# Dummy products around the group means, statistics aggregated in two steps, block 15's moments split over the chain, last origin rows issued by ScalarE

## The chip, the cores and the metric

One Trainium2 chip, all 8 cores, no exchange between them: each core computes one image of the batch. A core has TensorE (PE; PEld is its weight load), VectorE (DVE), ScalarE (ACT), GpSimd (POOL) and SyncE (SP), each with its own instruction queue run in order, and 16 DMA engines. The metric is the device time of the slowest core, in microseconds.

## What is computed

x is (8, 128, 128, 128) in f32, one image of 128 channels and 16384 pixels per core. Two layers, each added to its input:

```python
x = x + L0_conv(gn(x), w_qkv, w_out, b_out)   # linear attention, 4 heads of 32
x = x + L1_conv(gn(x), weight)                # 3x3 convolution, padding 1
# gn: 32 groups of 4 channels, mean and variance over the group and all pixels
# L0: k = softmax(wk x) over pixels; context = k v^T per head; out = w_out (context^T q) + b_out
```

The first layer is linear in x once the context is known, so it is one 128x128 matrix A per image. The kernel folds A and the second normalisation into the weights of the convolution. It needs the mean and variance of the first layer's output, and gets them from the matrix of second moments of x (the "covariance" bank).

## The kernel before

The pixels are cut into 16 blocks of 1024 (8 rows). Stages, in the order in which TensorE runs them:

**Load and head.** SP issues the 17 loads of x (block 15 in two halves), then `gmat`, `b_sb` and `wk_raw` (all three count on `weights_loaded`), then the first turned blocks of x and the other weights. As blocks 0 to 12 come in, TensorE turns them (`head_turn`, L356), ScalarE copies them out in rounded form, VectorE or GpSimd forms the rest (low part), and `head_moments` (L365, L368) sums the products of pixels into `cov_ps`. A split block costs one product of 256 columns in rounded type per 128 pixels, a whole block a full-precision product of 128 columns, which is two instructions. VectorE takes `bn_stats` of every half block (L784), 32 records of 6 numbers.

**Group means.** `bn_aggr` (L792) makes channel mean and variance out of the records; TensorE averages the means over the groups (L388), VectorE forms `var_in` (L798), TensorE averages it (L390), and while it sums the moments of block 11 (L368) VectorE, GpSimd (power, L1057) and ScalarE (L664) make the scaled key weights `wk_now`.

**Keys and Gram.** TensorE's loop over 16 blocks: key products (L400, two halves), turning of the exponentials (L412), Gram product (L427). VectorE takes the running maximum (L813), adds the Gram of the block before (`add_gram`, L823) and works off a list of jobs for the convolution's points; ScalarE does the exponential (L623) and empties the turned blocks (`evict`, L633).

**Tail of the moments.** Blocks 13 to 15 come from the turned copy of x. Block 15 is summed whole (`whole_tail`, L436): half ahead of the last Gram product, half behind it. Blocks 13 and 14 are split: ScalarE rounds them (L692) once the loop is over, VectorE takes the low parts (`split_low`, L902) behind `add_gram(14)`, and the 16 products (`split_tail`, L445) are dealt over the first three links of the chain, 5, 4 and 7.

**Chain.** Six small products, each waiting for VectorE (`fold`) and VectorE for it (L481 to L496). `second` (L925) needs the finished moments (`cov_done`) at link 3. `keep_clock` (L374) issues full-precision products of 128 columns whose result nobody reads, here and at the start of the kernel.

**Convolution.** 9 pieces of 6 units, 9 products each (L555, L556, L561), from about 123 us to 230 us; VectorE, ScalarE and GpSimd make windows and outputs beside it, SP stores each piece. The last piece is stored in three parts (L341 to L343): rows 1 and 2 after `spread`, row 0 after `origin_added`, row 3 after `edge_added`; the last two signals come from the last two additions on VectorE (L1020).

Of the kernel before, what the change touches and what calls it, by code (L numbers as in the profile page):

```python
# [15 lines left out]
CH, HEIGHT, WIDTH = 128, 128, 128  # L16
# [19 lines left out]
SPLIT_TAIL = (BLOCKS - 3, BLOCKS - 2)  # L36
WHOLE_TAIL = BLOCKS - 1

TAIL_LINKS = ((0, 5), (5, 9), (9, 16))
# [14 lines left out]
HEAD_PLACE = 1  # L54

# [36 lines left out]
WARM_FIRST, WARM_TURN, WARM_LINK, WARM_CHAIN = 12, 3, 3, 4  # L92

# [14 lines left out]
def build(nc, x, x_turned, w_key, w_value, w_query, w_out, b_out, w_top, w_middle, w_bottom, identity, group_mean, head_mask, out):  # L108
# [3 lines left out]
    with ctx:  # L112
# [9 lines left out]
        def placed(name, shape, offset, dt=f32):  # L122
# [57 lines left out]
        x_stats = sb("x_stats", [CH, 2 * BLOCKS * 6])  # L180
        moments = sb("moments", [CH, 2])
# [17 lines left out]
        cov_ps = psum[:, 7, 0:2 * CH]  # L199
        mat_ps, vec_ps, cols_ps, rows_ps = (psum[:, bank, 0:CH] for bank in range(4))  # L200
# [7 lines left out]
            head_turned head_high head_copied head_low_dve head_low_pool head_summed lows_taken tail_high tail_low cov_done weights_step weights_made stats_done moments_ready mean_done mean_taken dev_ready var_in_ready var_done  # L208
# [6 lines left out]
         head_turned, head_high, head_copied, head_low_dve, head_low_pool, head_summed, lows_taken, tail_high, tail_low, cov_done, weights_step, weights_made, stats_done, moments_ready, mean_done, mean_taken, dev_ready, var_in_ready, var_done,  # L215
# [94 lines left out]
        def _(sp):  # L310
# [30 lines left out]
            for made, part in ((spread, slice(1, 3)), (origin_added, slice(0, 1)), (edge_added, slice(3, 4))):  # L341
                sp.wait_ge(made, LAST_PIECE + 1)
                sp.dma_start(rows_of(t)[:, quads, part], stage_of(LAST_PIECE)[:, :, part]).then_inc(last_stored, 16)  # L343
# [5 lines left out]
        def _(pe):  # L349
# [30 lines left out]
            for b in range(HEAD_BLOCKS):  # L380
# [3 lines left out]
                for summed in MOMENTS_AFTER.get(b, ()):  # L384
                    head_moments(summed)
            pe.wait_ge(weights_loaded, 16 * 3)
            pe.wait_ge(moments_ready, 1)
            pe.matmul(stat_ps[:, 0:1], gmat[:, :], moments[:, 0:1], start=True, stop=True).then_inc(mean_done, 1)  # L388
            pe.wait_ge(var_in_ready, 1)
            pe.matmul(stat_ps[:, 1:2], gmat[:, :], var_in[:, :], start=True, stop=True).then_inc(var_done, 1)  # L390
            head_moments(HEAD_BLOCKS - 2)

# [37 lines left out]
            def whole_tail(h):  # L430
                b = WHOLE_TAIL

                pe.wait_ge(turned_loaded[b % TURNED], 16 * (b // TURNED + 1))
                for i in range(SUB):
                    pixels = xt[:, b % TURNED, SUB * h + i, 1:GRAM]
                    pe.matmul(cov_ps[:, 0:CH], pixels, pixels, start=False, stop=False)  # L436

# [736 lines left out]
```

## Time and profile before

| | before |
|---|---|
| median of 2 runs (lowest to highest) | 236.46 us (236.12 to 236.81) |
| the profiled execution, its own time | 236.37 us |
| its span on the slowest core (core 6) | 233.8 us |
| spans of the eight cores | 230.4 to 233.8 us |
| busy: PE, DVE, ACT, POOL | 225.0, 188.3, 118.0, 89.0 us |

The span runs from the first to the last instruction of a core. A page of the profile has the busy time of each engine and a chain that ended last, followed back from the last instruction to what released it. Rows of the timeline read: start, length, engine, line, operation, output and input with their sizes, number of instructions merged, and in brackets the idle time of the engine before them with what ended it. Granted clock 1.00 is 2.4 GHz, 0.50 is 1.2 GHz. Ends of matmuls are modelled.

### The profile page before, as it was taken

How to read it: one execution, taken by the hardware profiler on the slowest of the kernel's cores; microseconds unless marked ns; L12 is line 12 of the kernel's file. 1: busy time of each engine (PE TensorE's matmuls, PEld its weight loads, DVE VectorE, ACT ScalarE, POOL GpSimd, SP SyncE). 2: the span in 40 equal slices, each digit the busy share in tenths (PEclk: the TensorE clock that was granted, in tenths of full speed). 3: DMA queues.
4: the chain of work that ended last, by engine and by line, in shares of the span. 5: the costliest groups of instructions: out<-in, count | busy, mean ns of one | idle time of the engine just before them, and what ended most of it. 6: DMA issues, size and time to landing. Idle time of an engine off the chain costs nothing.

```text
span 233.8 us, 3543 instructions; the slowest of 8 cores (230.4 to 233.8 us)
## 1 busy us (share of the span) xinstructions
PE 225.0 (96%) x1328; PEld 187.8 (80%) x1328; DVE 188.3 (81%) x263; ACT 118.0 (50%) x200; POOL 89.0 (38%) x55
## 2 busy tenths in 40 slices
PE   8799987999999999999999999999999999999993
PEld 8699985578778778779998877878787877778993
DVE  0698962899989989985559878899999999996554
ACT  2377780456766548848157354836462634231221
POOL 1079995100000000000429990699999930000000
PEclk9999997999999999999999999999999999999999
DMA  5999996023253242250000000403104040422422
GB/s 146 266 313 334 310 326 197 0 81 102 93 164 110 90 175 99 90 170 14 1 0 3 0 0 1 182 0 135 46 0 182 0 179 0 179 91 93 179 90 90
DMA packets 8320, 26.50 MB, mean 113 GB/s; under 512 B 1008, under 2 KB 3056, under 8 KB 7408
## 3 DMA queue, kind: packets, MB, share of 16 engines
q1 hardware_dynamic: 8160, 26.22, 32.7%
q8 instruction: 10, 0.16, 0.3%
q10 hardware_dynamic: 144, 0.07, 0.1%
q14 instruction: 6, 0.05, 0.1%
HBM read 17.89 MB, written 8.39 MB: 112 GB/s over the span
## 4 chain that ended last, share of the span: by engine, by line
PE 81%; DMA 9%; SPq 4%; issue 2%; DVE 2%; POOL 0%; DVEq 0%; ACT 0%; POOLq 0%; ACTq 0%
PE psum L555 15%; PE psum L561 15%; PE psum L556 15%; PE psum L427 12%; PE psum L400 12%; DMA x_all<-in_x 9%; PE psum L412 6%; SPq L312 4%; PE psum L368 1%; DVE x_stats L784 1%; PE psum L516 1%; PE psum L445 1%; PE psum L436 1%; PE psum L530 1%; PE psum L519 1%
## 5 line engine op out<-in xcount | busy, mean ns | idle before, releaser
L555 PE MATMUL psum<-win_hi,wc_hi 128*128 128x512 f32 (+1 forms) x162 | 60.2, 378 | 0.0
L556 PE MATMUL psum<-win_lo,wc_hi 128*128 128x512 f32 (+1 forms) x162 | 59.3, 372 | 0.0
L561 PE MATMUL psum<-win_hi,wc_lo 128*128 128x512 f32 (+1 forms) x162 | 42.8, 372 | 0.0
L874 DVE TENSOR_TENSOR win_lo<-points,win_hi 128x1024 fp32r<-128x1024 f32 x24 | 38.2, 1597 | 1.9 <-ACT win_hi L646 1.3
L556 PEld LDWEIGHTS psum<-win_lo,wc_hi 128*128 128x128 f32 x162 | 30.6, 189 | 6.1
L555 PEld LDWEIGHTS psum<-win_hi,wc_hi 128*128 128x128 f32 x162 | 30.5, 188 | 6.1 <-issue 0.2
L1074 POOL TENSOR_TENSOR pool_sums<-x_all 128x1024 f32<-128x1024 f32 x4 | 10.4, 2608 | 64.2 <-issue 53.9
L561 PEld LDWEIGHTS psum<-win_hi,wc_lo 128*128 128x128 f32 x162 | 28.9, 189 | 6.0
L646 ACT ACTIVATE win_hi<-points 128x1024 fp32r<-128x1024 f32 x24 | 25.3, 1058 | 16.4 <-PE psum L561 16.4
L427 PE MATMUL psum<-space 128*128 128x129 f32 x256 | 31.2, 274 | 0.0
L400 PE MATMUL psum<-x_all,wk_now 128*128 128x512 f32 x64 | 30.4, 601 | 0.0
L427 PEld LDWEIGHTS psum<-space 128*128 128x128 f32 x256 | 29.9, 191 | 0.0
L633 ACT ACTIVATE space<-psum 128x512 f32<-128x512 f32 x32 | 17.4, 594 | 22.6 <-PE psum L412 22.6
L813 DVE TENSOR_SCALAR_CACHE_REDUCE space<-psum,neg_max 128x1024 f32<-128x1024 f32 x16 | 20.5, 1283 | 9.3 <-PE psum L400 9.2
L784 DVE BATCH_NORM_STATS2 x_stats<-x_all 128x6 f32<-128x512 f32 x32 | 19.8, 679 | 9.5 <-DMA x_all<-in_x 9.5
L412 PEld LDWEIGHTS psum<-ident,space 128*128 128x128 f32 x128 | 14.7, 141 | 8.1 <-issue 6.9
L623 ACT ACTIVATE space<-psum,neg_max 128x1024 f32<-128x1024 f32 x16 | 17.9, 1118 | 5.0 <-DVE space L813 5.0
L400 PEld LDWEIGHTS psum<-x_all,wk_now 128*128 128x128 f32 x64 | 11.3, 195 | 8.4 <-issue 8.4
L412 PE MATMUL psum<-ident,space 128*128 128x128 f32 x128 | 16.8, 274 | 0.1
L1009 DVE TENSOR_TENSOR stage<-stage,far_sum 128x1024 f32<-128x1024 f32 (+1 forms) x9 | 15.4, 1713 | 0.0
L1096 POOL TENSOR_TENSOR points<-points,x_all 128x1024 f32<-128x1024 f32 x4 | 10.6, 2642 | 10.5 <-ACT points L593 9.2
L1008 DVE SCALAR_TENSOR_TENSOR stage<-far_sum,stage 128x1024 f32<-128x1024 f32 (+1 forms) x9 | 14.3, 1592 | 0.1
(156 smaller groups left out, 343.8 us busy)
## 6 DMA issues: line engine op xcount, KB each, us to landing
space<-in_x_turned SPq DMA_DIRECT2D x16, 516.0 KB, 3.2
x_all<-in_x SPq DMA_DIRECT2D x15, 512.0 KB, 14.1
out<-stage SPq DMA_DIRECT2D x7, 1024.0 KB, 3.9
x_all<-in_x SPq DMA_DIRECT2D x2, 256.0 KB, 20.6
out<-stage SPq DMA_DIRECT2D x1, 512.0 KB, 2.6
out<-stage SPq DMA_DIRECT2D x1, 256.0 KB, 2.2
out<-stage SPq DMA_DIRECT2D x2, 128.0 KB, 2.2
base<-in_w_top SPq DMA_DIRECT2D x1, 192.0 KB, 11.4
```

What stands on the lines that cost most here:

```text
L400: last = pe.matmul(place, wk_now[:, :], block_of(b)[:, half], start=True, stop=True)
L412: last = pe.transpose(et_banks[h][:, i * 128:(i + 1) * 128], e_block[:, b % 2, at:at + 128], ident[:, :])
L427: last = pe.matmul(gram_ps, et[:, b % 2, n, :], xt[:, b % TURNED, n, :], start=(n == 0), stop=(n == 2 * SUB - 1))
L555: pe.matmul(place, wc_hi[:, i, w], hi, start=(c == 0), stop=False)
L556: pe.matmul(place, wc_hi[:, i, w], lo, start=False, stop=False)
L561: last = pe.matmul(place, wc_lo[:, i, w], win_hi[t % 2][:, i, quads, dx:dx + WIDTH], start=False, stop=(c == KSIZE - 1))
L623: act.activation(e_block[:, b % 2, :], key_ps[b % 2], ACT.Exp, bias=neg_max[:, b + 1:b + 2], scale=-1.0).then_inc(exp_ready, 1)
L633: act.activation(et[:, b % 2, SUB * h:SUB * (h + 1), :], et_banks[h].rearrange("n (s c) -> n s c", c=CH), ACT.Identity).then_inc(et_ready, 1)
L646: act.activation(inner(pair_of(win_hi[t % 2], pair)), pair_of(points_of(t), pair), ACT.Identity).then_inc(win_hi_ready, 1)
L784: last = dve.bn_stats(x_stats[:, 6 * j:6 * j + 6], block_of(b)[:, h * HALF:(h + 1) * HALF])
L813: dve.tensor_scalar(e_block[:, b % 2, :], key_ps[b % 2], 1.0, neg_max[:, b:b + 1], ALU.mult, ALU.min, accum_out=neg_max[:, b + 1:b + 2]).t ...
L874: dve.tensor_tensor(lo, pair_of(points_of(t), pair), hi.bitcast(f32), ALU.subtract).then_inc(win_lo_ready, 1)
```

## The change

Four things are edited.

1. Dummy products on TensorE into bank 0 (`warm_ps`): two when the last half of block 14 has its statistics and one when the first half of block 15 has them (`late_stats`), two behind the mean product, three behind the moments of block 11, ahead of the keys.
2. After block 12's statistics VectorE aggregates the first 26 records, and writes the result as one record in the place of the 26th (count, mean, count times variance, for both halves: six instructions of one column). The last aggregation reads from there: 7 records.
3. Block 15 is split like 13 and 14, `whole_tail` is gone. The 24 products are dealt: 4 ahead of the last Gram product, 5 behind it, then 5, 4 and 6 over the links. ScalarE's rounded parts move into its loop, behind the evictions and the exponential of blocks 13, 14 and 15. VectorE's low parts: two ahead of `add_gram(14)`, the third behind it.
4. The store of row 0 of the last piece is issued by ScalarE at its end, no longer by SP between the other two.

```diff
@@ -33,10 +33,10 @@
 TAIL_BLOCKS = 3
-SPLIT_TAIL = (BLOCKS - 3, BLOCKS - 2)
-WHOLE_TAIL = BLOCKS - 1
-TAIL_LINKS = ((0, 5), (5, 9), (9, 16))
+SPLIT_TAIL = tuple(range(BLOCKS - TAIL_BLOCKS, BLOCKS))
+TAIL_BEFORE, TAIL_AFTER = (0, 4), (4, 9)
+TAIL_LINKS = ((9, 14), (14, 18), (18, 24))
@@ -54,6 +54,9 @@
 HEAD_PLACE = 1
+STATS_EARLY = 13
 TILE_ROWS = 16
 TILES = HEIGHT // TILE_ROWS
@@ -90,6 +93,7 @@
 WARM_FIRST, WARM_TURN, WARM_LINK, WARM_CHAIN = 12, 3, 3, 4
+WARM_STATS, WARM_MEAN, WARM_KEYS = (2, 1), 2, 3
 WEIGHTS_AFTER = (3, 4, 5)
@@ -178,6 +182,7 @@
             "wk_raw", "wk_now", "wv_sb", "wq_raw", "wq_now", "wo_sb", "ident", "gmat", "mask"))
         x_stats = sb("x_stats", [CH, 2 * BLOCKS * 6])
+        early_stats = sb("early_stats", [CH, 6])
         moments = sb("moments", [CH, 2])
         means = sb("means", [CH, 2])
@@ -197,6 +202,7 @@
         head_ps = [psum[:, 2 * n:2 * n + 2, :].rearrange("n b (s c) -> n (b s) c", c=CH) for n in range(HEAD_PAIRS)]
         cov_ps = psum[:, 7, 0:2 * CH]
+        warm_ps = psum[:, 0, 0:CH]
         mat_ps, vec_ps, cols_ps, rows_ps = (psum[:, bank, 0:CH] for bank in range(4))
         form_ps = psum[:, 6, 0:CH]
...
@@ -338,7 +344,7 @@
                 sp.dma_start(rows_of(t)[:, quads], stage_of(p)).then_inc(stored[t % 2] if t + 1 < TILES else last_stored, 16)
             t, quads = PIECES[LAST_PIECE]
-            for made, part in ((spread, slice(1, 3)), (origin_added, slice(0, 1)), (edge_added, slice(3, 4))):
+            for made, part in ((spread, slice(1, 3)), (edge_added, slice(3, 4))):
                 sp.wait_ge(made, LAST_PIECE + 1)
                 sp.dma_start(rows_of(t)[:, quads, part], stage_of(LAST_PIECE)[:, :, part]).then_inc(last_stored, 16)
@@ -383,12 +389,18 @@
                 for summed in MOMENTS_AFTER.get(b, ()):
                     head_moments(summed)
+            pe.wait_ge(*head_freed(HEAD_BLOCKS - HEAD_PAIRS))
+            for n, times in enumerate(WARM_STATS):
+                pe.wait_ge(late_stats, n + 1)
+                keep_clock(times, ident[:, :], warm_ps)
             pe.wait_ge(weights_loaded, 16 * 3)
             pe.wait_ge(moments_ready, 1)
             pe.matmul(stat_ps[:, 0:1], gmat[:, :], moments[:, 0:1], start=True, stop=True).then_inc(mean_done, 1)
+            keep_clock(WARM_MEAN, ident[:, :], warm_ps)
             pe.wait_ge(var_in_ready, 1)
             pe.matmul(stat_ps[:, 1:2], gmat[:, :], var_in[:, :], start=True, stop=True).then_inc(var_done, 1)
             head_moments(HEAD_BLOCKS - 2)
+            keep_clock(WARM_KEYS, ident[:, :], warm_ps)
             def key(b):
                 if b >= 2:
@@ -427,23 +439,15 @@
                         last = pe.matmul(gram_ps, et[:, b % 2, n, :], xt[:, b % TURNED, n, :], start=(n == 0), stop=(n == 2 * SUB - 1))
                 last.then_inc(gram_done, 1)
-            def whole_tail(h):
-                b = WHOLE_TAIL
-                pe.wait_ge(turned_loaded[b % TURNED], 16 * (b // TURNED + 1))
-                for i in range(SUB):
-                    pixels = xt[:, b % TURNED, SUB * h + i, 1:GRAM]
-                    pe.matmul(cov_ps[:, 0:CH], pixels, pixels, start=False, stop=False)
-            def split_tail(link):
-                for at in range(*TAIL_LINKS[link]):
+            def split_tail(begin, end):
+                for at in range(begin, end):
                     n, i = divmod(at, 2 * SUB)
                     if i == 0:
                     parts = tail_parts[:, n, i, :]
                     last = pe.matmul(cov_ps, parts[:, 0:CH], parts, start=False, stop=(at + 1 == TAIL_LINKS[-1][1]))
-                if link + 1 == len(TAIL_LINKS):
+                if end == TAIL_LINKS[-1][1]:
                     last.then_inc(cov_done, 1)
             for b in range(2):
@@ -463,9 +467,9 @@
                     pe.wait_ge(query_scaled, 1)
                     pe.transpose(query_ps, wq_raw[:, :], ident[:, :]).then_inc(query_turned, 1)
-            whole_tail(0)
+            split_tail(*TAIL_BEFORE)
             gram_product(BLOCKS - 1)
-            whole_tail(1)
+            split_tail(*TAIL_AFTER)
             for place in (cols_ps, rows_ps):
                 pe.matmul(place, ident[:, :], ident[:, :], start=True, stop=False)
@@ -499,7 +503,7 @@
                 chain(n)
                 if n < len(TAIL_LINKS):
-                    split_tail(n)
+                    split_tail(*TAIL_LINKS[n])
                 if n in WARM_LINKS:
                     keep_clock(WARM_LINK, ident[:, :], et_banks[1][:, 0:CH] if n < CHAIN - 2 else cov_ps[:, 0:CH])
@@ -656,6 +660,12 @@
                         last = act.activation(tap_ident[:, u, :], ident[:, :], ACT.Identity, scale=TAPS[u][1])
                 last.then_inc(weights_made, 1)
+            def tail_high_part(n):
+                b = SPLIT_TAIL[n]
+                rows_used(act, 2 * WINDOW + 2 * BLOCK * n, 2 * BLOCK)
+                act.wait_ge(turned_loaded[b % TURNED], 16 * (b // TURNED + 1))
+                act.activation(tail_parts[:, n, :, 0:CH], xt[:, b % TURNED, :, 1:GRAM], ACT.Identity).then_inc(tail_high, 1)
             act.wait_ge(weights_loaded, 16 * 3)
             act.activation(wk_raw[:, :], wk_raw[:, :], ACT.Identity, scale=-1.0).then_inc(wk_negated, 1)
@@ -678,6 +688,8 @@
                 if b in WEIGHTS_AFTER:
                     finish_weights(WEIGHTS_AFTER.index(b))
+                if b in SPLIT_TAIL:
+                    tail_high_part(SPLIT_TAIL.index(b))
             def beside_pair(place):
                 for n, beside in enumerate(SCALED_BESIDE):
@@ -685,11 +697,6 @@
                         scale_points(POOL_EARLY + n, beside.index(place))
-            act.wait_ge(key_done, BLOCKS)
-            rows_used(act, 2 * WINDOW, 2 * WINDOW)
-            for n, b in enumerate(SPLIT_TAIL):
-                act.wait_ge(turned_loaded[b % TURNED], 16 * (b // TURNED + 1))
-                act.activation(tail_parts[:, n, :, 0:CH], xt[:, b % TURNED, :, 1:GRAM], ACT.Identity).then_inc(tail_high, 1)
             beside_pair(-1)
             def with_edges(dst, src, table):
@@ -770,6 +777,10 @@
                 if ahead:
                     high(t + 2, 2)
+            t, quads = PIECES[LAST_PIECE]
+            act.wait_ge(origin_added, LAST_PIECE + 1)
+            act.dma_start(rows_of(t)[:, quads, 0:1], stage_of(LAST_PIECE)[:, :, 0:1]).then_inc(last_stored, 16)
         @block.vector
         def _(dve):
@@ -777,19 +788,35 @@
                 dve.wait_ge(signal, value)
+            def fold_early_stats():
+                count = STATS_EARLY * BLOCK // 2
+                dve.wait_ge(stats_done, 1)
+                then(early_done, 1, dve.bn_aggr(early_stats[:, 1:3], x_stats[:, 0:6 * 2 * STATS_EARLY]))
+                record = x_stats[:, 6 * (2 * STATS_EARLY - 1):6 * 2 * STATS_EARLY]
+                for half in range(2):
+                    dve.memset(record[:, 3 * half:3 * half + 1], float(count))
+                    dve.tensor_copy(record[:, 3 * half + 1:3 * half + 2], early_stats[:, 1:2])
+                    last = dve.tensor_scalar(record[:, 3 * half + 2:3 * half + 3], early_stats[:, 2:3], float(count), None, ALU.mult)
+                last.then_inc(stats_done, 1)
             for b in range(BLOCKS):
                 for h in range(2):
                     dve.wait_ge(x_loaded[b + h if b == BLOCKS - 1 else b], 16)
                     last = dve.bn_stats(x_stats[:, 6 * j:6 * j + 6], block_of(b)[:, h * HALF:(h + 1) * HALF])
+                    if 0 <= 2 * BLOCKS - 2 - j < len(WARM_STATS):
+                        last.then_inc(late_stats, 1)
+                if b == STATS_EARLY - 1:
+                    last.then_inc(stats_done, 1)
+                    fold_early_stats()
                 if b in DVE_LOWS_AFTER:
                     turned = DVE_LOWS[DVE_LOWS_AFTER.index(b)]
                     dve.tensor_tensor(head_part(turned, 1), head_bank(turned), head_part(turned, 0).bitcast(f32), ALU.subtract).then_inc(head_low_dve, 1)
             last.then_inc(stats_done, 1)
-            dve.wait_ge(stats_done, 1)
-            then(moments_ready, 1, dve.bn_aggr(moments[:, :], x_stats[:, :]))
+            dve.wait_ge(stats_done, 3)
+            then(moments_ready, 1, dve.bn_aggr(moments[:, :], x_stats[:, 6 * (2 * STATS_EARLY - 1):]))
             dve.wait_ge(mean_done, 1)
             group = stat_ps[:, 0:1]
@@ -886,6 +913,12 @@
             for _ in range(FIRST_JOBS):
                 next_job()
+            def split_low(n):
+                b = SPLIT_TAIL[n]
+                dve.wait_ge(tail_high, n + 1)
+                high, low = (tail_parts[:, n, :, part * CH:(part + 1) * CH] for part in range(2))
+                dve.tensor_tensor(low, xt[:, b % TURNED, :, 1:GRAM], high.bitcast(f32), ALU.subtract).then_inc(tail_low, 1)
             for b in range(BLOCKS):
                 if b >= 2:
@@ -895,15 +928,11 @@
                 for _ in range(DVE_JOBS[b]):
                     next_job()
-            def split_low(n):
-                b = SPLIT_TAIL[n]
-                dve.wait_ge(tail_high, n + 1)
-                high, low = (tail_parts[:, n, :, part * CH:(part + 1) * CH] for part in range(2))
-                dve.tensor_tensor(low, xt[:, b % TURNED, :, 1:GRAM], high.bitcast(f32), ALU.subtract).then_inc(tail_low, 1)
+            for n in range(TAIL_BLOCKS - 1):
+                split_low(n)
             add_gram(BLOCKS - 2)
-            for n in range(len(SPLIT_TAIL)):
-                split_low(n)
+            split_low(TAIL_BLOCKS - 1)
             add_gram(BLOCKS - 1)
             def fold(n):
```

## Rows read from the trace of the kernel before

**Rows 1.** The page, chain that ended last: shares of the span by engine.
```profile
PE 81%; DMA 9%; SPq 4%; issue 2%; DVE 2%; POOL 0%; DVEq 0%; ACT 0%; POOLq 0%; ACTq 0%
```
**Rows 2.** Table of cores: first to last instruction, mean granted clock of TensorE.
```profile
core 3: 233.6 us, clock 0.990
...
core 5: 231.2 us, clock 0.999
core 6: 233.8 us, clock 0.993
core 7: 232.1 us, clock 0.990
```
**Rows 3.** Stretches of core 6: length, busy PE, PEld, DVE, ACT, POOL, PEclk, DMA, GB/s.
```profile
34.40:36.90 2.50, 0.35 (x2) 0.30 (x2) 1.85 (x5) 0.27 (x2) 0.84 (x1) 1.00 1.00 310
36.90:40.40 3.50, 3.31 (x12) 2.79 (x13) 0.48 (x4) 0.40 (x1) 2.45 (x2) 0.51 0.52 172
```
**Rows 4.** Timeline of core 6, statistics to keys: start, us, what, [idle before, releaser].
```profile
29.69 1.29 DVE L784 BATCH_NORM_STATS2 x_stats<-x_all 128x6 f32<-128x512 f32 x2 [0.33 <-DMA x_all<-in_x]
...
32.43 2.47 DVE L784 BATCH_NORM_STATS2 x_stats<-x_all 128x6 f32<-128x512 f32 x4 [1.45 <-DMA x_all<-in_x]
...
34.37 0.30 ACT L661 ACTIVATE wk_raw<-wk_raw 128x128 f32<-128x128 f32 x1
34.94 1.02 DVE L792 BATCH_NORM_AGGREGATE moments<-x_stats 128x2 f32<-128x192 f32 x1
...
36.10 0.35 PE L388 MATMUL psum<-moments,gmat 128*128 128x1 f32 x2 [1.75 <-DVE moments L792]
...
36.65 0.15 DVE L796 COPY means<-psum 128x1 f32<-128x1 f32 x1
...
39.39 4.07 PE L400 MATMUL psum<-x_all,wk_now 128*128 128x512 f32 x8
```
**Rows 5.** Timeline of core 5, means to keys.
```profile
34.38 0.38 PE L388 MATMUL psum<-moments,gmat 128*128 128x1 f32 x2 [0.21 <-DMA wk_raw<-in_w_key]
...
35.40 0.38 PE L390 MATMUL psum<-var_in,gmat 128*128 128x1 f32 x2 [0.63 <-DVE var_in L798]
...
37.19 3.67 PE L400 MATMUL psum<-x_all,wk_now 128*128 128x512 f32 x8 [0.36 <-ACT wk_now L664]
```
**Rows 6.** Timeline of core 7, the mean product.
```profile
33.64 0.38 PE L388 MATMUL psum<-moments,gmat 128*128 128x1 f32 x2 [0.58 <-DMA wk_raw<-in_w_key]
```
**Rows 7.** Timeline of core 3, weight load of the mean product, and the keys.
```profile
35.37 0.30 PEld L388 LDWEIGHTS psum<-moments,gmat 128*128 128x128 f32 x2 [1.12 <-DMA wk_raw<-in_w_key]
...
38.17 5.19 PE L400 MATMUL psum<-x_all,wk_now 128*128 128x512 f32 x8 [0.35 <-ACT wk_now L664]
```
**Rows 8.** Timeline of core 6, the tail of the moments and the chain's first links.
```profile
107.91 1.09 ACT L633 ACTIVATE space<-psum 128x512 f32<-128x512 f32 x2 [0.62 <-PE psum L412]
...
108.88 2.00 ACT L692 ACTIVATE tail_parts<-space 128x1024 fp32r<-128x1024 f32 x2
...
109.87 1.05 PE L436 MATMUL psum<-space 128*128 128x128 f32 x8
110.08 0.35 DVE L823 SCALAR_TENSOR_TENSOR gram<-gram,alpha,psum 128x129 f32<-128x129 f32 x1 [2.55 <-PE psum L427]
110.34 2.35 DVE L902 TENSOR_TENSOR tail_parts<-space,tail_parts 128x1024 fp32r<-128x1024 f32 x2
...
110.77 1.95 PE L427 MATMUL psum<-space 128*128 128x129 f32 x16
...
113.92 0.83 PE L445 MATMUL psum<-tail_parts 128*128 128x256 f32 x5
...
115.79 1.07 PE L445 MATMUL psum<-tail_parts 128*128 128x256 f32 x7
```
**Rows 9.** Timeline of core 6, the end.
```profile
230.17 1.44 SPq L343 DMA_DIRECT2D out<-stage  x3
230.24 0.75 DVE L1020 TENSOR_TENSOR stage<-stage,psum 128x256 f32<-128x256 f32 x2
```

## What is predicted, and why

> **What bounds the kernel now.** I read the page first, then the table of cores, then the clock by stretch, and only then single instructions. The page's chain that ended last is TensorE for 81% of the span [rows 1]; what is left is the load of x at the start, waits of a few tenths, and the last stores. So a microsecond only counts if it lies where TensorE waits, or where it runs slowly. The table of cores [rows 2] says where to look: core 6 is slowest with 233.8 us, core 3 has 233.6, core 5 only 231.2, and the mean granted clock is 0.999 on core 5 against 0.990 to 0.993 on cores 3, 6 and 7. The clock by stretch on core 6 [rows 3] finds the loss in one place: full before 36.90, 0.51 between 36.90 and 40.40, full again behind it. That is 2.4 GHz, 1.2 GHz, 2.4 GHz. Before it fell, TensorE had been busy for 0.35 us out of 2.50.
>
> That stretch is the turn from the statistics to the first key products. The timeline of core 6 [rows 4] shows it: the last four statistics instructions start at 32.43, the aggregation of all 32 records (L792) takes 1.02 us, TensorE forms the group means at 36.10 after 1.75 us of idleness, and the keys run from 39.39 for 4.07 us. Core 5 does the same work at full clock [rows 5]: means at 34.38, keys at 37.19, 3.67 us. Behind the keys every core needs about the same time to its end: core 6 from 43.46 to 233.8, core 5 from 40.86 to 231.2, both 190.3 us [rows 2, 4, 5]. A gain ahead of the keys' end is therefore a gain at the end, core by core, and the slowest core is what is timed.
>
> **The change, part by part.** The sum is made for core 6 against its own execution, 236.37 us (span 233.8 and 2.57 around it); the median of the runs, 236.46, is 0.09 above that.
>
> *Statistics in two steps.* The last aggregation reads 7 records instead of 32, 42 numbers instead of 192. The 1.02 us of L792 shrink in proportion to 0.22; the shortest vector instruction near it takes 0.15 (L796) [rows 4], and a start-up of that size on top of the proportional part of the rest gives 0.34. I take 0.30, a gain of 0.72, with 0.15 as the other end (0.87). It reaches TensorE only if the small weights, for which the mean product also waits, are there. On core 6 they are: ScalarE's first step on the key weights, behind the same loads, runs at 34.37, and the new means would come at 36.10 - 0.72 = 35.38 [rows 4]. On cores 5 and 7 the mean product was released by that very load [rows 5, 6], so there the step gains nothing. On core 3 the weight load of the mean product names it too [rows 7]; I count nothing there.
>
> What is added for it: one aggregation of 156 numbers (0.83 by proportion), six column instructions of at most 0.15, and two waits of VectorE on itself, each at most the 0.14 between the end of L792 (35.96) and TensorE's start. That is 1.5 to 2.0 us behind block 12's statistics. On core 6 the cover is the idle time before blocks 13 and 14, 0.33 + 1.45 = 1.78 us [rows 4]; so the cost is 0, at worst 0.2. Where that cover is gone and the weights are early, a core would lose up to 2.0 - 0.72 = 1.3; the statistics of blocks 13 to 15 are what would be late. Core 5, which waits only 0.21 us for its weights, is nearest to that [rows 5], but its 231.2 leaves it 0.8 under the 232.0 that comes out for core 6 below.
>
> *Dummy products.* A dummy is a full-precision product of 128 columns, two instructions. Eight such instructions of block 15's moments fill 0.90 us from 109.87 to 110.77 [rows 8], so a dummy costs 0.22 us. Three sit ahead of the means (0.67), two behind them (0.45, in a wait of 0.63 on core 5), three ahead of the keys (0.67). The first five lie in idle time; the third of them needs the first half of block 15, half a block before the aggregation. The last three stand before the keys in order: the idle time there is 0.36 us on core 5 [rows 5], so they could cost 0.31. As the ends of matmuls are modelled with their drain, the queue really comes free earlier; I take 0.15, with 0 and 0.31 as the ends.
>
> What they buy depends on whether the clock stays. In core 5's idle stretches, 0.21 + 0.63 + 0.36 = 1.20 us, the clock held; on core 7, with 0.58 before the means and otherwise the same, it fell (mean 0.990) [rows 2, 5, 6]. With the dummies core 6 keeps some 0.6 us ahead of the means and 0.2 behind them, under core 5's sum. So I take the full clock: means to keys 39.39 - 36.10 = 3.29 becomes core 5's 2.81, a gain of 0.48, and the keys' 4.07 become 3.67, a gain of 0.40 [rows 4, 5].
>
> The Trainium skill ("TensorE: Matmul & The Clock Gate", What's actually happening) says that the gate judges recent activity in a window that runs freely and does not start with the kernel. By that rule a gap of one size may cost the clock in one execution and not in another, which is the first rival below.
>
> *Block 15's moments split.* Sixteen full-precision instructions go (2 x 0.90 us) and eight split products come: seven take 1.07 us and five 0.83, so 0.12 each, 0.96 together [rows 8]. TensorE has 0.84 us less to do, but these products were fillers. Ahead of the last Gram product the filler shrinks from 0.90 to four products, 0.48, and ends at 110.35. That product then waits for VectorE's addition of the Gram before it, 110.08 + 0.35, plus the 0.14 seen above: 110.57 instead of 110.77, a gain of 0.20. Behind it the chain waits for VectorE, which moves along. In the links 5, 4 and 7 products become 5, 4 and 6: another 0.12 in the last one. I take 0.32; the ends are 0, and 0.84 if every removed instruction were on the path.
>
> This rests on two covers. ScalarE's second rounded part now runs ahead of the last evictions: 1.0 us (half of L692's 2.00) in an idle time of 0.62, so they end at 109.4 instead of 109.0, over a microsecond before the product that needs them. VectorE's first two low parts run ahead of the addition: 2.35 us (L902) in an idle time of 2.55 [rows 8]. That leaves 0.2. If the second rounded part were late by more, each tenth would delay the addition, the Gram product and the chain alike. The third low part has the Gram product's 1.95 us as its cover.
>
> *The origin rows.* The three last issues on SP take 1.44 us from 230.17, and the last starts at about 231.1; the edge product it needs ends at 230.24 + 0.75 = 230.99 [rows 9]. The issue moved to ScalarE, which is idle by then, was thus almost wholly beside a wait: at most 0.1 to gain. The same bytes go to the same memory. I take 0.
>
> The Trainium skill ("Trainium Kernel Development and Optimization", Key Constraints) says that issuing from several engines saves only the sequencer's issue time. By it one issue, a third of the 1.44 us or nearly half a microsecond, would be gained; the row gives at most 0.1.
>
> *Sum for core 6:* -0.72 - 0.48 + 0.15 - 0.40 - 0.32 = -1.77, that is 236.37 - 1.77 = 234.6 us. Core 3 loses its half-clock time in the keys, 5.19 to 3.67 [rows 5, 7], pays 0.15 and gains 0.32: 233.6 - 1.69 = 231.9, just below core 6's 232.0. The gain does not hang on one core.
>
> **Rivals.** *The clock falls anyway* on the core that ends last, since the idle time still left meets the wrong moment. For: core 7 fell with only 0.37 us more idle than core 5. Against: what is left is under core 5's. Then only the statistics and the tail count, and the dummies cost up to 0.31: 236.37 - 0.72 + 0.31 - 0.32 = 235.6.
>
> *The statistics step brings nothing*, because the weights land later on the slowest core, as on cores 5 and 7, or the early fold eats it. Then 236.37 - 0.48 + 0.15 - 0.40 - 0.32 = 235.3. If the tail gave nothing either, 235.6.
>
> *Slower than before: the clock falls in the chain.* From 110 on TensorE has 0.84 us less work, and in the links it already waits for VectorE at every step. If that brought the clock down there, the price at the length seen on core 6, 3.5 us at half clock, would be 1.75 us if TensorE is the bound, which just cancels the gain; it decides from 3.6 us of such time on. Lasting to the first convolutions, twice that length, it would give 234.6 + 3.5 = 238.1. Against it: core 6's mean clock of 0.993 is used up by the one fall known (0.49 x 3.5 / 233.8 = 0.007) [rows 2, 3], so none happens there now, and only some 0.5 us of idle time is added, in pieces.
>
> **How the numbers follow.** Forecast 0.62; clock falls anyway 0.17; statistics bring nothing 0.15; slower through the chain 0.04; the rest, no change at all, 0.02. The upper end, 235.7, takes in the first two rivals. The lower comes from the far bounds: 0.87 for the statistics, no cost of dummies, 0.84 in the tail and 0.1 at the end give 2.7 us, so 233.7. A measurement of this kernel can tell about 2% from no change, here 4.7 us. No case reaches that on the fast side, and a fall of the clock in the chain only if it lasted: faster 0.02, same 0.97, slower 0.01.
>
> **What would show it.** Right: granted clock of 1.00 from 34 to 44 on nearly all cores, keys of about 3.7 us, an aggregation of some 0.3 us, the mean product released by the weights on most cores, 190.0 us from the end of the second keys to the end. Wrong: a stretch near 0.5 around 37, an aggregation over 0.5, block 14's statistics starting after the fold rather than after the load, a wait of TensorE for VectorE before the last Gram product longer than 0.3, or a clock under 1.00 between 110 and 126. If the keys start more than 3.1 us after the means at full clock, the dummies are dearer than I took them.

## The result, and the profile after

The changed kernel takes 233.67 us (median of 11 runs, 233.26 to 235.89) against 236.73 (236.12 to 237.83, 10 runs) beside it: ratio 0.9885, 95% interval 0.9854 to 0.9916. That is the lower end of the predicted range, 233.7 to 235.7: the gain is 2.7 us by the ratio, where 1.8 was forecast. The profiled execution took 233.27 us, with a span of 231.4 and 1.87 around it. Against the execution of before that is -3.10: -2.4 in the span and -0.70 outside it. Executions with a whole die slowed, or over 1.5% above the fastest of their kernel, are left out of the ratios: two of e12's twelve, and three of 29 of the kernel before in the set of e5, e6, e8 and e10.

The table of cores of the changed kernel; before, six of the eight showed a fall of the clock between 34 and 44 us.

```profile
core 3: 230.7 us, clock 1.000
core 4: 231.3 us, clock 1.000
core 5: 229.6 us, clock 1.000
core 6: 230.1 us, clock 0.999
core 7: 231.4 us, clock 0.998
```

Cores 3, 6 and 7 stood at 0.990 to 0.993 before [rows 2]. The stretches of core 7, the slowest now, in the columns of [rows 3]:

```profile
34.00:36.00 2.00, 1.67 (x13) 1.29 (x12) 1.08 (x7) 0.31 (x1) 0.86 (x1) 1.00 0.97 316
36.00:38.00 2.00, 2.00 (x17) 1.95 (x17) 0.16 (x1) 0.41 (x1) 1.54 (x2) 1.00 0.96 329
38.00:42.00 4.00, 4.00 (x15) 2.14 (x14) 2.25 (x4) 1.00 (x1) 2.56 (x2) 1.00 0.31 104
```

The granted clock (third figure from the end) is 1.00 throughout, where core 6 had 0.51 over 3.5 us; TensorE is busy 1.67 of 2 us where it was 0.35 of 2.5. The timeline of the same core shows what fills it, from the fold of the early records to the keys:

```profile
29.28 0.86 DVE L794 BATCH_NORM_AGGREGATE early_stats<-x_stats 128x2 f32<-128x156 f32 x1
...
30.39 0.14 DVE L799 TENSOR_SCALAR x_stats<-early_stats 128x1 f32<-128x1 f32 x1
30.45 3.65 DVE L806 BATCH_NORM_STATS2 x_stats<-x_all 128x6 f32<-128x512 f32 x6
...
33.71 0.83 PE L380 MATMUL psum<-ident 128*128 128x128 f32 x6
34.13 0.34 DVE L819 BATCH_NORM_AGGREGATE moments<-x_stats 128x2 f32<-128x42 f32 x1
34.78 0.38 PE L398 MATMUL psum<-moments,gmat 128*128 128x1 f32 x2 [0.25 <-DMA wk_raw<-in_w_key]
35.03 0.69 PE L380 MATMUL psum<-ident 128*128 128x128 f32 x4
...
35.80 0.38 PE L401 MATMUL psum<-var_in,gmat 128*128 128x1 f32 x2
36.05 1.21 PE L374 MATMUL psum<-head_parts 128*128 128x256 f32 x8
...
37.09 0.83 PE L380 MATMUL psum<-ident 128*128 128x128 f32 x6
37.75 3.60 PE L412 MATMUL psum<-x_all,wk_now 128*128 128x512 f32 x8
```

The fold takes 1.2 us (29.28 to 30.45), the last aggregation 0.34. From means to keys it is 2.97 us and the keys take 3.60; core 5 at full clock had 2.81 and 3.67 [rows 5]. The only idle time of TensorE left is 0.25 us, ended by the weights. But the six statistics instructions behind the fold (30.45) start as the fold ends, with no wait for a load: block 13 had landed by then, and it was the fold that held them up. That is so on six of the eight cores; cores 1 and 5 wait for a load of x only ahead of the last one (1.49 and 0.32 us).

The tail of the moments on core 7, where core 6 had [rows 8]:

```profile
105.51 2.35 DVE L920 TENSOR_TENSOR tail_parts<-space,tail_parts 128x1024 fp32r<-128x1024 f32 x2
106.16 1.95 PE L439 MATMUL psum<-space 128*128 128x129 f32 x16
...
107.86 0.71 PE L449 MATMUL psum<-tail_parts 128*128 128x256 f32 x4
108.14 0.35 DVE L850 SCALAR_TENSOR_TENSOR gram<-gram,alpha,psum 128x129 f32<-128x129 f32 x1 [0.28 <-PE psum L439]
...
108.60 2.02 PE L439 MATMUL psum<-space 128*128 128x129 f32 x16
...
113.54 0.96 PE L449 MATMUL psum<-tail_parts 128*128 128x256 f32 x6
```

The last Gram product waits for VectorE's addition (108.14 + 0.35, then 108.60), as foreseen. From the end of the second keys (41.35) to the end of the span it is 190.05 us, on most other cores 189.9, against 190.3 before. The end of core 7:

```profile
227.83 1.23 SPq L349 DMA_DIRECT2D out<-stage  x2
227.91 0.75 DVE L1049 TENSOR_TENSOR stage<-stage,psum 128x256 f32<-128x256 f32 x2
228.36 0.40 ACTq L782 DMA_DIRECT2D out<-stage  x1
```

From the end of that VectorE row to the end of the span it is 2.74 us, before 2.81 [rows 9]: the store's new engine brings at most 0.07.

### The profile page after: what moved, and what is told of

It is laid out like the page before. It is cut to its first block, busy times and chain, and to the rows that moved or that the text cites. A ratio compares the mean times of both kernels' runs of the same rounds, so it can differ in the third digit from the quotient of the medians.

```text
span 231.4 us, 3570 instructions; the slowest of 8 cores (229.6 to 231.4 us)
## 1 busy us (share of the span) xinstructions
PE 224.6 (97%) x1336; PEld 187.3 (81%) x1336; DVE 189.9 (82%) x271; ACT 119.2 (52%) x201; POOL 89.0 (38%) x55
## 4 chain that ended last, share of the span: by engine, by line
PE 53%; issue 25%; POOL 1%; ACT 1%; DVEq 0%; DVE 0%; POOLq 0%; ACTq 0%
PE psum L559 15%; PE psum L565 15%; PE psum L560 15%; PE psum L439 2%; PE psum L412 2%; PE psum L424 1%; POOL pool_sums L1103 1%; PE psum L520 1%; PE psum L534 1%; PE psum L523 1%; ACT space L627 0%; PE psum L521 0%; POOL rstd L1159 0%; ACT space L637 0%; DVEq L116 0%
## 5 line engine op out<-in xcount | busy, mean ns | idle before, releaser
L412 PE MATMUL psum<-x_all,wk_now 128*128 128x512 f32 x64 | 29.9, 592 | 0.0
```

The costliest lines, as they stand in the source:

```text
L412: last = pe.matmul(place, wk_now[:, :], block_of(b)[:, half], start=True, stop=True)
```

## The experiments

Each kernel ran beside the kernel before on the same chip, in sets on several chips; the ratio is always against the kernel before in the same set, and is not simply that of the two medians. So a difference of medians between two rows of different sets also holds what the chips differ by. "Around" is the time less the slowest core's span. "Falls" counts the cores, of eight in the profiled execution, with a granted clock under 0.9 in a stretch between 34 and 44 us. "Packet" is told below. Times are medians.

| kernel | time us | ratio (95%) | slowest span | around | falls | packet |
|---|---|---|---|---|---|---|
| before, 29 runs of the first set | 236.47 | | 233.80 | 2.63 | 6 | behind |
| changed kernel | 233.67 | 0.9885 (0.9854 to 0.9916) | 231.80 | 1.85 | 0 | ahead |
| e1: without dummies | 236.18 | 0.9985 (0.9963 to 1.0008) | 234.35 | 1.81 | 3 | amid |
| e2: one aggregation | 233.93 | 0.9921 (0.9892 to 0.9949) | 232.05 | 1.86 | 1 | ahead |
| e3: row 0 stored by SP | 233.34 | 0.9883 (0.9848 to 0.9917) | 231.45 | 1.89 | 0 | ahead |
| e4: before, row 0 by ScalarE | 236.36 | 0.9992 (0.9974 to 1.0011) | 233.75 | 2.58 | 4 | behind |
| e5: old tail | 234.15 | 0.9901 (0.9871 to 0.9931) | 232.40 | 1.75 | 0 | ahead |
| e6: before, new tail | 237.35 | 1.0017 (0.9989 to 1.0044) | 235.55 | 1.78 | 4 | amid |
| e7: before, dummies | 234.47 | 0.9912 (0.9878 to 0.9946) | 232.70 | 1.79 | 1 | ahead |
| e8: means wait for `gmat` alone | 234.21 | 0.9890 (0.9858 to 0.9923) | 232.35 | 1.89 | 0 | ahead |
| e9: no dummies ahead of the keys | 235.25 | 0.9930 (0.9904 to 0.9956) | 233.45 | 1.78 | 0 | amid |
| e10: before, 4 more dummies at the start | 235.68 | 0.9954 (0.9930 to 0.9978) | 233.80 | 1.88 | 3 | ahead |
| e11: eleven dummies | 234.17 | 0.9884 (0.9853 to 0.9916) | 232.35 | 1.88 | 0 | ahead |

e12 follows in the text. The order here is that of the argument.

### The store: e3, e4

Row 0's store back to SP, and ScalarE's store alone on the kernel before.

> The changed kernel with the last origin rows issued by SyncE again, between the two others. Theory A (as forecast, the issue lay beside a wait): the span grows by 0.1 us at most, what lies around the span stays at 1.87 us, 233.7 to 233.8 us. Rival B (the 0.7 us that the changed kernel lost outside its span come from this store): the time around the span is 2.5 to 2.6 us, 234.3 to 234.4 us.

> The kernel before with only the last origin rows issued by ScalarE. Theory A: no change, 236.6 to 236.7 us, with 2.57 us around the span. Rival B (the store explains the 0.7 us outside the span): about 1.87 us around the span, 0.6 to 0.8 us less, 235.9 to 236.1 us.

Ratios 0.9883 against 0.9885, and 0.9992: nothing, in the span or around it (2.58 against 2.63).

### The time around the span: e10, e12

The store being out, 0.7 us around the span needed another cause. The record of DMA packets has one of a queue that brings instructions. The question is when its last packet comes. Core 6 of the kernel before, from the end of its span (233.8) on, queue, packets, MB, share:

```profile
core 6 of [0, 1, 2, 3, 4, 5, 6, 7], span 233.8 us
...
q8 instruction: 1, 0.02, 1.1%
```

and core 7 of the changed kernel, from 212 us to the end of its span:

```profile
core 7 of [0, 1, 2, 3, 4, 5, 6, 7], span 231.4 us
...
q8 instruction: 1, 0.02, 0.3%
```

The time of the packet is given here against the end of VectorE's last row: before, it comes 4.4 to 4.7 us behind it on six cores, which is 1.7 to 1.9 behind the end of the span (on two it is not in the record); after, 4.1 to 4.3 ahead of it on all eight. TensorE has 1328 matmul instructions before and 1336 after, and as many weight loads. So only the length of its stream was changed in the kernel before:

```diff
-WARM_FIRST, WARM_TURN, WARM_LINK, WARM_CHAIN = 12, 3, 3, 4
+WARM_FIRST, WARM_TURN, WARM_LINK, WARM_CHAIN = 16, 3, 3, 4
```

> The kernel before with four more dummy products at the very start, where TensorE waits for the identity (16 against 12); nothing else. They lengthen TensorE's instruction stream by 16 instructions, as the change does, and cost nothing by the timeline. Theory F (the time around the span depends on where the end of TensorE's stream lies among its instruction fetches): 11 packets on that instruction queue within the span instead of 10, and about 1.85 us around the span instead of 2.6, so 235.7 us. Rival: no change, 236.5 us with 10 packets and 2.6 us.

Four dummies in the wait for the first loads, 1336 instructions: the packet is 4.1 to 4.3 us ahead on all cores, 1.88 us lie around the span instead of 2.59 beside it, and the kernel is faster by 0.22 to 0.70% although its clock falls as before. Then the reverse, the changed kernel with 1328:

```diff
-WARM_FIRST, WARM_TURN, WARM_LINK, WARM_CHAIN = 12, 3, 3, 4
+WARM_FIRST, WARM_TURN, WARM_LINK, WARM_CHAIN = 8, 3, 3, 4
```

> The changed kernel with 8 instead of 12 dummies at the very start (they lie in the wait for the first loads), so that TensorE has 1328 matmul instructions as in the kernel before, not 1336. Theory of the fetch: the length of TensorE's stream decides when the last packet of instructions is fetched; with 1336 or more it comes 6 to 9 us ahead of the end of the span on all cores and 1.85 us lie around the span, with 1328 it came 1.7 to 1.9 us behind the end. Then it comes late here too on at least half of the cores, the time around the slowest core's span is 2.2 to 3.0 us in most executions, and the whole is 234.2 to 234.7 us although the span stays at 231.8. Rival, that the other parts of the change (VectorE's eight instructions more, ScalarE's store) move the fetch: it stays 7 us ahead of the end, 1.85 us around the span, 233.7 us. If the clock falls in the emptier start, the load of x hides it; a span longer by over 0.5 would say that it does not.

Ratio 0.9919 (0.9899 to 0.9939), so some 0.8 us of the gain is lost; around the span lie 2.66 us (2.36 to 3.02), and six cores have the packet 4.5 to 4.6 us behind VectorE's last row again, two not in the record. The whole missed its expectation (median 235.54, where 234.2 to 234.7 was expected): its slowest span is 232.95, 1.15 above the changed kernel's 231.80. The kernel before is 0.90 longer in this set too (234.70 against 233.80), so 0.25 is left that could be the emptier start; this is not settled. The three kernels with 1328 (before, e4, e12) behave alike, and so do those with 1336 to 1344.

The Trainium skill ("Runtime: NRT & Kernel Launch", Instruction fetch mechanics) says that each engine's sequencer refills its instructions in blocks of 16 KiB through a DMA queue of its own, at a cost that is mostly hidden. The packets agree (0.02 MB each); at the end of this program the cost is not hidden.

### Dummies ahead of the keys, and more of them: e9, e11

```diff
-WARM_STATS, WARM_MEAN, WARM_KEYS = (2, 1), 2, 3
+WARM_STATS, WARM_MEAN, WARM_KEYS = (2, 1), 2, 0
```

> The changed kernel without the three dummies just ahead of the keys (the five around the means stay). If these three only cost what was forecast for them (0.15 us) and the other five hold the clock, then 233.5 us, and the span of the cores at full clock falls by 0.1 to 0.2 from 230.8. If they are needed to hold the clock, the slowest core falls in most executions and the time is about 235.4 us.

By its time, 235.25 us, the three dummies look needed. The trace says otherwise. In the profiled execution the clock held on all eight cores, and from means to keys core 2, the slowest, took 2.82 us with a wait, against 2.97 without one in the changed kernel:

```profile
35.38 0.38 PE L398 MATMUL psum<-moments,gmat 128*128 128x1 f32 x2
...
38.20 3.67 PE L412 MATMUL psum<-x_all,wk_now 128*128 128x512 f32 x8 [0.35 <-ACT wk_now L674]
```

So they cost the 0.15 that was taken. The time of this execution (235.27 us) is lost at the end. Core 5 ends its last work at 228.66, like core 7 of the changed kernel, but its span at 233.4 instead of 231.4. What SP waits for from 222 us on, total, times and longest, first in the changed kernel (core 7), then here (core 5):

```profile
SPq L352 <- DMA out<-stage: 1.9, 1, 1.9
```
```profile
SPq L352 <- DMA out<-stage: 3.8, 1, 3.8
```

And the packets and stores of core 5 from 228.66 us to the end of its span; the last figure of a store is its time to landing:

```profile
q8 instruction: 1, 0.02, 2.4%
...
out<-stage ACTq DMA_DIRECT2D x1, 128.0 KB, 2.3
out<-stage SPq DMA_DIRECT2D x1, 128.0 KB, 4.2
```

With 1330 matmul instructions the packet comes 0.2 us behind VectorE's last row on this core, amid the last stores, and the store of the last row lands after 4.2 us, where the changed kernel has 2.2. Four of the eight cores have that, and from VectorE's last row to the end of the span they take 4.3 to 4.7 us; the other four have the packet behind the span and take 2.7 to 2.9. e1 and e6, with 1320, do the same: 3.8 to 4.2 us on six cores of e1, 4.0 to 4.7 on four of e6, the slowest core among them in both. On the other 98 cores of the fourteen profiled executions it is 2.7 to 3.1. So there are three places, and three prices: ahead, nothing; behind, 0.7 to 0.8 us outside the span; amid the stores, 1.0 to 2.0 us inside it. What decides between the last two on a core is not shown.

Less 1.6 (core 2, 4.35 against 2.75), e9 would take about 233.6: no more than the changed kernel. That is argued from one execution. In three of its twelve the slowest core has a mean clock of only 0.986 to 0.990, so without these dummies the clock may still fall more often; the kernel without them but with 1336 instructions was not tried.

More of them, `(3, 2), 3, 3`:

> The changed kernel with eleven dummies instead of eight: three and two ahead of the means, three behind them, three ahead of the keys. If the clock falls that are left (2 of 12 executions) come from the idle time that is left, none or one of some 12 executions falls; the price is up to 0.45 us for dummies that no longer fit into the waits (0.22 us each, two ahead of the means and one behind), so 233.7 to 234.1 us. If the falls come from elsewhere, two or three of 12 fall as before and the median is the same or higher.

No core fell in six executions (mean clocks of 0.997 and more), and the ratio is the same, 0.9884: what rarer falls would save does not show.

### The dummies: e1, e7

```diff
-WARM_STATS, WARM_MEAN, WARM_KEYS = (2, 1), 2, 3
+WARM_STATS, WARM_MEAN, WARM_KEYS = (0, 0), 0, 0
```

> The changed kernel without its eight dummy products; the rest of the change stays. Theory A (the dummies hold the clock): the granted clock falls to half around 36 to 40 us on most cores, the keys take 4 to 5.3 us instead of 3.60 on those, the keys start about 0.15 us sooner after the means (2.8 us), and the time is 1.0 to 1.5 us above the changed kernel's: 234.7 to 235.2 us. Rival B (the earlier statistics alone shorten the idle time enough): no fall on most cores, time within 0.2 us of the changed kernel's 233.7, or below it.

By the medians 2.5 us are lost. Core 5 ends last in the profiled execution, with 234.2 us; its mean product and keys, and three stretches:

```profile
35.34 0.35 PE L398 MATMUL psum<-moments,gmat 128*128 128x1 f32 x2 [1.32 <-DMA wk_raw<-in_w_key]
...
38.12 4.80 PE L412 MATMUL psum<-x_all,wk_now 128*128 128x512 f32 x8
```
```profile
34.00:36.00 2.00, 0.37 (x3) 0.30 (x2) 0.36 (x3) 0.44 (x2) 1.02 (x1) 1.00 1.00 337
36.00:38.00 2.00, 1.67 (x10) 1.67 (x10) 0.61 (x5) 0.40 (x1) 1.01 (x2) 0.74 0.87 307
38.00:42.00 4.00, 4.00 (x9) 1.85 (x9) 0.76 (x1) 0.00 (x0) 3.08 (x2) 0.70 0.25 81
```

Busy 0.37 us of 2, then the fall, and keys of 4.80 us. But this core also has the packet amid its stores: 4.2 us from VectorE's last row to the end instead of 2.75, so by this core 1.4 of the 2.5 are not the clock's, and some 1.1 are left for the dummies. Now the other way round, the kernel before with the eight dummies and nothing else.

> The kernel before with the eight dummy products as the only addition (aggregation in one step, tail and last stores as before). Theory of the clock: the dummies alone bring the slowest core from 233.8 us to about 232.3 (no second step of the statistics, +0.25; the tail as before, +0.5; less what remains of the forecast), and the stream of instructions shifted by 16 entries brings the time around the span from 2.6 to 1.85: 234.1 to 234.5 us in all, granted clock of 1.00 between 36 and 42 on at least six of eight cores. Rival, that all three parts are needed together: the clock still falls on the slowest core in most executions and the time is 235.7 to 236.2, with only the 0.75 around the span gained. Theory of the fetch: 11 packets of instructions in the span; if 10, then about 2.6 us around it.

2.40 us less than the 236.87 of its set: 1.9 in the span (234.60 to 232.70), 0.9 around it (medians taken singly do not add up exactly). So the dummies are worth 1.9 us by themselves and some 1.1 when the rest is there, and as a side effect they lengthen the stream (1344, packet ahead). They do not end the falls by themselves: in 6 of the 12 executions the slowest core still has a mean clock of 0.993, in the changed kernel 0.990 in 2 of 12.

### The statistics: e2, e8

```diff
...
-            then(moments_ready, 1, dve.bn_aggr(moments[:, :], x_stats[:, 6 * (2 * STATS_EARLY - 1):]))
+            then(moments_ready, 1, dve.bn_aggr(moments[:, :], x_stats[:, :]))
```

and the fold left out.

> The changed kernel with a single aggregation of all 32 records and no early fold; dummies, tail and stores stay as changed. Theory A (weights release the mean product on most cores, so the two steps only help a core whose pixels came last): the aggregation takes 1.02 us again, the means come 0 to 0.7 us later by core, the slowest core loses 0.2 to 0.6 us: 233.9 to 234.3 us. Rival B (the two steps carry most of the gain that the forecast missed): 234.7 or more. Rival C (the weights hide all of it): within 0.1 us of 233.7.

Undoing the two steps costs 0.26 us by the medians and 0.85 by the ratios: in 5 of the 12 executions the slowest core has a mean clock of 0.993 or less, against 2 of 12 in the changed kernel. The intervals overlap, so neither figure is shown. The trace shows why the two steps bring so little: over the eight cores of one execution each, the last aggregation ends at 33.83 us on average without the fold and at 33.84 with it. The last step is 0.68 us shorter, but the 1.2 us of the fold have pushed the statistics back. Two cores of e2 show a second reason, and something about the clock. Core 0, then core 6, mean product and keys:

```profile
35.48 0.38 PE L398 MATMUL psum<-moments,gmat 128*128 128x1 f32 x2 [1.09 <-DMA wk_raw<-in_w_key]
...
39.25 4.43 PE L412 MATMUL psum<-x_all,wk_now 128*128 128x512 f32 x8
```
```profile
35.96 0.38 PE L398 MATMUL psum<-moments,gmat 128*128 128x1 f32 x2 [1.50 <-DMA wk_raw<-in_w_key]
...
38.92 3.60 PE L412 MATMUL psum<-x_all,wk_now 128*128 128x512 f32 x8
```

The weights release both, although the aggregation over 32 records had ended at 34.50 and 33.97. And the clock fell on core 0 after 1.09 us of idle time but held on core 6 after 1.50. If the weights are what is waited for, a wait for `gmat` alone might help:

```diff
...
-            pe.wait_ge(weights_loaded, 16 * 3)
+            pe.wait_ge(gmat_loaded, 16)
...
```

> The changed kernel in which the first mean product waits for the averaging matrix alone, with a semaphore of its own; the key weights, which land later, are waited for where they are used. Theory A (after the change the landing of the key weights releases the mean product on most cores, by 0.2 to 0.6 us): the means follow the aggregation by 0.12 us on every core, the median time falls by 0.2 to 0.4 us: 233.2 to 233.4 us. Rival B (the key weights are needed so soon behind that the wait only moves to ScalarE's scaling, or the idle time is gone for nothing): within 0.1 us of 233.65.

It does not show: ratio 0.9890 against 0.9885, over six executions. On core 0 the mean product now starts at 34.75 us, ahead of the first step on the key weights (35.82); but core 5, the slowest, ends its aggregation only at 35.86.

### The tail: e5, e6

The changed kernel with the tail of before, and the kernel before with the new tail only.

```diff
-SPLIT_TAIL = tuple(range(BLOCKS - TAIL_BLOCKS, BLOCKS))
+SPLIT_TAIL = (BLOCKS - 3, BLOCKS - 2)
+WHOLE_TAIL = BLOCKS - 1
...
```

> The changed kernel with the tail of the moments as before (block 15 whole, blocks 13 and 14 split after the loop, 5, 4 and 7 products in the links); dummies, two-step statistics and ScalarE's store stay. Theory A (the tail is worth what its shorter fillers give): 190.3 us instead of 189.9 from the end of the second keys to the end, so the span and the time grow by 0.3 to 0.45 us: 234.0 to 234.1 us, with 1.85 us around the span. Rival B (the tail's other instruction stream is what took 0.75 us off the time around the span): 2.4 to 2.7 us around the span, 234.7 to 234.9 us.

> The kernel before with only the tail of the moments changed. Theory A: 0.3 to 0.45 us less than the kernel before, 236.0 to 236.2 us, with 2.6 us around the span. Rival B (the tail also takes the time around the span down): 1.85 us around the span and 1.1 us less, 235.3 to 235.4 us.

Undone, it costs 0.5 us (234.15 against 233.67; the slowest span 232.40 against 231.80), 0.4 by the ratios, whose intervals overlap. The trace is clearer: from the end of the second keys to the end it is 190.2 to 190.4 us again on six of the eight cores, where the changed kernel mostly has 189.9. Alone it seems to cost as much: 237.35 against 236.83. But its slowest core takes 4.7 us from VectorE's last row to its end, 2.0 more than before: less that, its slowest span is 233.6 against 234.15 in its set, a gain of 0.6. The new tail has eight instructions less than the old, and by itself moves the packet to the dearest place.

## Why the prediction was right or wrong

**What bounds the kernel, and the clock: right.** The slowest core was slow by its fall of the clock: its mean clock is 0.993 or less in all 29 runs of before, and in 2 of 12 of the changed kernel. The dummies make the fall rare, though not without the other parts (e1, e7). The terms at full clock came out as sized: means to keys 2.97 against 2.81 + 0.15, keys 3.60 against 3.67.

**What the fall costs: under-sized.** The step priced it on core 6 at 0.48 + 0.40, less 0.15: 0.73 us. The dummies take some 1.1 us off the slowest span beside the other parts and 1.9 alone. Core 6's fall was one of the mild ones: its keys took 4.07 us, on the other five cores that fell 4.85 to 5.37. Over the 29 runs of before, the cores with a mean clock of 0.993 or less have a mean span of 232.70 us, the others 230.83; that is not the price of the clock alone, as a core whose pixels come late both waits longer and ends later.

**Statistics in two steps: over-sized, and its cover failed.** The step took the full 0.72. Undoing it costs 0.26 by the medians (e2). The durations were near (0.34 for the aggregation against 0.30, 1.2 us for the fold against 1.5 to 2.0), but the fold is not hidden: on six of the eight cores the statistics of blocks 13 to 15 start behind it and not behind their loads, which the prediction had named as a sign of being wrong. The 1.78 us of idle time that were to cover it were core 6's; on the other seven cores of that execution VectorE waited 0.34 to 1.26 us there. So the second rival is right in its mechanism, with both its reasons (its 235.3 us took over the other terms, which failed elsewhere): the fold eats the gain, and the slowest core waits for its weights, while on five of the eight TensorE comes from its own work with no wait over 0.2 us. The expectation that the weights would release the mean product on most cores failed with it: they do on two.

**The tail: right in mechanism, a little small.** 0.32 was taken. The profile shows 0.43 (core 6 before, core 7 after; from the second-last Gram product to the first convolution 14.85 us before, 14.42 after), of it 0.24 ahead of the last Gram product, and e5 and e6 0.5 to 0.6. No core's clock fell in the chain.

**The store: right.** Nothing (e3, e4). The Trainium skill's rule ("Trainium Kernel Development and Optimization", Key Constraints), by which nearly half a microsecond of issue time would be saved, finds nothing to save here: the stores wait for the last additions.

**The step that failed: "span 233.8 and 2.57 around it", with the 2.57 carried over unchanged.** It is 1.87 after: 0.70 of the 1.33 us by which the forecast missed the profiled execution. No term stood for it. The change moves TensorE's stream from 1328 to 1336 matmul instructions, and its last block then arrives ahead of the last stores and no longer behind the end (e10, e12). Within the span the errors nearly cancel, which is luck: -1.77 forecast, -2.0 between the medians (233.80 to 231.80), of which the removals show some 1.1 for the dummies, 0.26 for the statistics and 0.5 for the tail.

**The first rival is real but rare.** In 2 of 12 executions the slowest core still fell, and they took 235.89 and 235.49 us, where the rival said 235.6. The Trainium skill's rule of a window that runs freely ("TensorE: Matmul & The Clock Gate", What's actually happening) agrees with the two cores of e2: a wait of 1.50 us held the clock, one of 1.09 lost it.

## What to carry to other kernels

Look at when the last packet of instructions comes: amid the last stores it cost up to 2.0 us here, behind the end 0.7, and a few dummies in a wait at the start move it ahead; without that look, e1, e6 and e9 read as effects of their edits that they are not. Price a fall of the clock from several cores and runs, not from one core's stretch. A shorter step ahead of a product that also waits for a load gains only where the load is early, and work moved ahead of it is free only where the data come later still: look at every core for that.

## What was not expected of the hardware

The fetch of instructions and the stores meet: where one packet of 0.02 MB comes amid the last stores, the store of 128 KB lands after 3.3 to 4.2 us instead of 2.2 (e1, e9). The clock's fall has no fixed length: 3.5 us at half speed on core 6 before, and on core 6 of e6, in the same columns, longer:

```profile
36.00:38.00 2.00, 1.96 (x9) 1.96 (x10) 0.33 (x3) 0.40 (x1) 1.10 (x2) 0.50 0.76 247
38.00:40.00 2.00, 2.00 (x5) 1.01 (x5) 0.00 (x0) 0.00 (x0) 2.00 (x2) 0.50 0.28 98
40.00:42.00 2.00, 2.00 (x4) 0.92 (x3) 0.00 (x1) 0.00 (x0) 1.01 (x1) 0.51 0.06 19
```
